# Re-ordering the start and the side work of the shared-expert blocks in a fused attention and MoE kernel

## The edit

At the end of the last expert job, "pair sums" moves from ahead of the job's gate products to behind the first half of its activation and behind the weight sums of block 0, and takes in the splits of two token sums ("pair highs"). "pair splits" (the other three) moves ahead of product 1 and `copy 1`. The weight sums of block 1 move behind the last job's down products. In every block the low parts of the four mixed weight sums (`low p`) are made by GpSimd and no longer by VectorE. The side jobs stand at other products: joins and finishes now follow products 1, 5, 6 (and 2, where a block has four), and no longer 3 and 4; `scale` may stand behind four products in place of two.

```diff
--- before.py
+++ after.py
@@ -416,7 +416,7 @@
                     split_gate(j + 5)
                 else:
                     mix(0, gate_end[w - 1])
-                    do("pair highs")
+                    do("pair sums")
 
     mul_end, act_end = {}, {}
 
@@ -502,12 +502,8 @@
     for j in range(JOBS):
         if j == JOBS - 3:
             do("fetch pair")
-        if j == JOBS - 2:
-            do("fetch tokens", 3, ("gate", 4 + j, "r", 0, 1), range(4))
         do("load down", j + 6)
         between = iter(())
-        if j == JOBS - 1:
-            do("pair sums")
         if ORDER[j] < FULL:
             rows_gate(j)
             if j < JOBS - 1:
@@ -516,12 +512,14 @@
             between = rows_and_weights(j)
             next(between)
             strip_gate(j)
+            if j == JOBS - 2:
+                do("fetch tokens", 3, row_left[1], range(4))
             for _ in range(3):
                 next(between)
         if j == JOBS - 1:
+            do("pair splits", gate_end[4 + j])
             first = block(0, (1, 2, 5, 6, 7, 3, 4))
             next(first)
-            do("pair splits", gate_end[4 + j])
         if j:
             rows_down(j - 1, between)
         if ORDER[j] >= FULL:
@@ -558,8 +556,8 @@
         yield
 
     next(first)
+    rows_down(JOBS - 1, among())
     mix(1, gate_end[4 + JOBS - 1])
-    rows_down(JOBS - 1, among())
     split_down(BASE + 1)
     do("load gate", BASE + 2)
     do("load down", BASE + 2)
@@ -568,13 +566,14 @@
     for _ in first:
         pass
 
-
-    side = {(1, 3): "j0", (1, 4): "j1", (2, 1): "j2", (2, 3): "j3", (2, 4): "j4", (3, 1): "j5", (3, 5): "f0", (3, 3): "j6", (3, 4): "j7",
-            (4, 1): "j8", (4, 5): "f1", (4, 3): "j9", (4, 4): "j10", (5, 1): "j11", (5, 5): "f2", (5, 3): "j12", (5, 4): "j13",
-            (6, 1): "j14", (6, 5): "f3", (6, 3): "j15", (6, 4): "f4", (7, 1): "f5", (7, 5): "f6", (7, 4): "f7"}
+    side = {1: (("join", 0), ("join", 1), ("join", 2)), 2: (("join", 3), ("join", 4), ("join", 5)),
+            3: (("join", 6), ("join", 7), ("finish", 0), ("finish", 1)), 4: (("join", 8), ("join", 9), ("finish", 2), ("finish", 3)),
+            5: (("join", 10), ("join", 11), ("join", 12)), 6: (("join", 13), ("join", 14), ("join", 15)),
+            7: (("finish", 4), ("finish", 5), ("finish", 6), ("finish", 7))}
     for b in range(1, 8):
         u = b // 2
         downs = pair_down(u - 1, 2 + b % 2) if u else iter(())
+        jobs = iter(side[b])
         for p in block(b, (1, 5, 6, 2, 7, 3, 4)):
             if p == 1 and b < 7:
                 do("mix sums", b + 1, mul_end[b - 1])
@@ -584,11 +583,11 @@
             if p == 2 and b < 7:
                 do("mix high sums", b + 1)
                 do("mix low", b + 1)
-            if p in (1, 3):
+            if p in (1, 6, 2, 3):
                 scale()
-            if (b, p) in side:
-                kind, i = side[b, p][0], int(side[b, p][1:])
-                (join if kind == "j" else finish)(i)
+                kind, i = next(jobs, (None, 0))
+                if kind:
+                    (join if kind == "join" else finish)(i)
             if p in (5, 2) or p in (3, 4) and b < 7:
                 next(downs, None)
         if b == 2:
@@ -1316,7 +1315,7 @@
                     elif p == 4:
                         e.wait_ge(*on("low", "m", b, 2))
                     else:
-                        e.wait_ge(*on("low", "m", b, 3))
+                        e.wait_ge(*on("low p", "m", b))
                     if b == 0:
                         e.wait_ge(*(on("low", "f", 2, 3) if name in ("B11", "B21") else on("low", "pair", name)))
                     if p == 6:
@@ -1613,8 +1612,6 @@
                                     ALU.subtract).then_inc(*mark("low", "m", b, 0))
                     e.wait_ge(*on("high", "m", b, 2))
                     e.tensor_tensor(mixed(GL, b, 2), quarter(3, b), mixed(GH, b, 2).bitcast(F32), ALU.subtract).then_inc(*mark("low", "m", b, 2))
-                    e.wait_ge(*on("high", "m", b, 3))
-                    e.tensor_tensor(mixed(GL, b, 3, 4), mixed(GL_, b, 3, 4), mixed(GH, b, 3, 4).bitcast(F32), ALU.subtract).then_inc(*mark("low", "m", b, 3))
                 elif step == "pair sums":
 
                     q1, q2 = pairs_[:, 0, :, :], pairs_[:, 1, :, :]
@@ -1629,10 +1626,8 @@
                     e.tensor_tensor(t2, r2, q1, ALU.subtract).then_inc(*mark("pair sum", 2))
                     e.wait_ge(*on("pair sum", 0))
                     e.tensor_tensor(q2, q2, q1, ALU.add).then_inc(*mark("pair sum", 4))
-                elif step == "pair highs":
-                    r1, r2 = XL1_[:, 0:2, :], XL1_[:, 2:4, :]
                     e.wait_ge(*on("high", "pair", "T3"))
-                    for name in ("T3", "B22"):
+                    for name in ("B22", "T3"):
                         e.tensor_tensor(tokens_of(name, True), r1 if name == "T3" else r2, tokens_of(name, False).bitcast(F32), ALU.subtract).then_inc(*mark("low", "pair", name))
                 elif step == "pair splits":
                     for name, raw in (("T1", pairs_[:, 0, :, :]), ("T2", xg_[:, 1, :, :]), ("T4", pairs_[:, 1, :, :])):
@@ -1881,8 +1876,8 @@
                     b, = a
                     e.wait_ge(*on("mixed", b, 4))
                     e.activation(mixed(GH, b, 3, 4), mixed(GL_, b, 3, 4), ACT.Copy).then_inc(*mark("high", "m", b, 3))
-                elif step == "pair highs":
-                    e.wait_ge(*on("pair sum", 2))
+                elif step == "pair sums":
+                    e.wait_ge(*on("pair sum", 3))
                     e.wait_ge(*on("gate", 4 + JOBS - 2, "r", 0, 1))
                     for name in ("B22", "T3"):
                         e.activation(tokens_of(name, False), XL1_[:, 0:2, :] if name == "T3" else XL1_[:, 2:4, :], ACT.Copy).then_inc(*mark("high", "pair", name))
@@ -2066,6 +2061,10 @@
                     e.tensor_tensor(s2, s1, quarter(0, b), ALU.subtract).then_inc(*mark("mixed", b, 2))
                     e.wait_ge(*on("mixed", b, 2))
                     e.tensor_tensor(s4, quarter(1, b), s2, ALU.subtract).then_inc(*mark("mixed", b, 4))
+                elif step == "mix low":
+                    b, = a
+                    e.wait_ge(*on("high", "m", b, 3))
+                    e.tensor_tensor(mixed(GL, b, 3, 4), mixed(GL_, b, 3, 4), mixed(GH, b, 3, 4).bitcast(F32), ALU.subtract).then_inc(*mark("low p", "m", b))
                 elif step == "recurrence over":
                     e.wait_ge(*on("lgcopy", 15))
                     e.wait_ge(*on("dma x1t3", 15))
```

## The program it belongs to

```python
probs = jax.nn.softmax(x @ w_gate, axis=-1)
topk_w, topk_ids = jax.lax.top_k(probs, 2)
gu = jnp.einsum('th,ehf->etf', x, w_gate_up)        # 2048 tokens, H=512, I_MOE=256
eo = jnp.einsum('eti,eih->eth', silu_and_mul(gu), w_down)
routed = jnp.einsum('te,eth->th', combine, eo)
shared = silu_and_mul(x @ w_sh_gate_up) @ w_sh_down  # I_SH=1024
x = layernorm(x + routed + shared)
```

## Baseline

| What | Value |
|---|---|
| time, median of 3 (lowest to highest) | 713.8 us (712.84 to 715.55) |
| profiled execution: its time, its span | 713.8 us, 711.6 us |
| TensorE busy over the span | 668.1 us (94%) |
| VectorE, ScalarE, GpSimd busy | 464.1, 317.6, 323.0 us |
| TensorE busy, 540 to 550 us; granted clock | 2.75 of 10 us; 0.92 |
| TensorE busy, 550 to 560 us; granted clock | 9.02 of 10 us; 0.57 |
| TensorE busy, 580 to 600 us; granted clock | 17.95 of 20 us; 0.91 |
| TensorE busy, 600 to 620 us; granted clock | 18.24 of 20 us; 1.00 |
| TensorE busy, 620 to 640 us; granted clock | 17.00 of 20 us; 0.91 |
| TensorE busy, 640 to 660 us; granted clock | 18.71 of 20 us; 1.00 |
| TensorE busy, 660 to 680 us; granted clock | 17.32 of 20 us; 0.91 |

### Profiler output for the unedited kernel

The page is one execution under the profiler, slowest core; times in us unless marked ns, Lnnn a source line. Parts: engine busy times, 40 slices in busy tenths (PEclk is TensorE's granted clock), DMA queues, the critical chain, the costliest instruction groups (busy, mean ns, idle before and its releaser), DMA issues.

```text
span 711.6 us, 16598 instructions
## 1 busy us (share of the span) xinstructions
PE 668.1 (94%) x6780; PEld 528.7 (74%) x6780; DVE 464.1 (65%) x783; ACT 317.6 (45%) x551; POOL 323.0 (45%) x340
## 2 busy tenths in 40 slices
PE   9999999999999999999999999999995889889893
PEld 7767777677777787878887888888874667667682
DVE  5874955958655453788765445445578468887866
ACT  5343543544555323411234566556674543334333
POOL 0656576687455420110043354435523454676524
PEclk9999999999999999999999999999999899999998
DMA  8213234143524250000625786666492245333213
GB/s 281 88 28 86 64 104 129 49 146 102 151 77 137 53 162 31 13 1 0 237 84 199 252 298 209 229 254 220 158 371 80 92 135 191 106 99 104 60 46 133
DMA packets 66576, 93.53 MB, mean 131 GB/s; under 512 B 17025, under 2 KB 32129, under 8 KB 66497
## 3 DMA queue, kind: packets, MB, share of 16 engines
q1 hardware_dynamic: 60816, 73.81, 31.0%
q0 software_dynamic: 5680, 18.62, 8.9%
HBM read 68.61 MB, written 23.79 MB: 130 GB/s over the span
## 4 chain that ended last, share of the span: by engine, by line
PE 55%; POOL 14%; DVE 13%; issue 12%; ACT 4%; DVEq 0%; POOLq 0%; ACTq 0%
PE bank L1197 6%; PE bank L1457 6%; PE zbank L1420 5%; PE wbank L1420 5%; PE bank L1346 5%; PE bank L1252 4%; PE zbank L1305 3%; PE wbank L1305 3%; POOL xg L2108 3%; PE zbank L1433 2%; PE bank L1305 2%; PE wbank L1231 2%; PE zbank L1215 2%; POOL za L2025 2%; DVE x L1720 1%
## 5 line engine op out<-in xcount | busy, mean ns | idle before, releaser
L2057 POOL TENSOR_TENSOR xl<-RAW,xh 128x1024 fp32r<-128x1024 f32 x23 | 55.9, 2432 | 132.0 <-ACT xh L1865 132.0
L2081 POOL DMA_INDIRECT xg<-x1d,idxu x39 | 42.1, 1079 | 70.8 <-DVE idxu L1005 41.2
L1940 ACT ACTIVATE ah<-sg 128x512 fp32r<-128x512 f32 x32 | 20.2, 632 | 102.1 <-DVE sg L1606 102.1
L2108 POOL DMA_INDIRECT xg<-yd,SI x32 | 34.2, 1069 | 34.8 <-DVE x L1720 28.8
L1346 PE MATMUL bank<-xh,ah 128*128 128x512 f32 x112 | 45.9, 410 | 2.8 <-DVE al L1662 1.1
L1197 PE MATMUL bank<-xh,GH 128*128 128x512 f32 x112 | 47.7, 426 | 0.8 <-DVE kS L1498 0.8
L1596 DVE TENSOR_TENSOR GL<-RAW,GH 128x1024 fp32r<-128x1024 f32 x34 | 40.9, 1224 | 10.7 <-ACT GH L1860 7.1
L1672 DVE TENSOR_TENSOR x<-bank,x 128x512 f32<-128x512 f32 x64 | 42.4, 681 | 7.0 <-PE bank L1346 6.9
L1346 PE MATMUL bank<-xl,ah 128*128 128x512 f32 x112 | 44.3, 396 | 0.0
L1197 PE MATMUL bank<-xl,GH 128*128 128x512 f32 x112 | 44.1, 394 | 0.2
L1346 PE MATMUL bank<-xh,al 128*128 128x512 f32 x112 | 44.2, 395 | 0.0
(11 more groups left out here) (364 smaller groups left out, 2050.6 us busy)
## 6 DMA issues: line engine op xcount, KB each, us to landing
RAW<-in_wgu SPq DMA_DIRECT2D x13, 1024.0 KB
yd<-RAW SPq DMA_DIRECT2D x39, 256.0 KB, 5.5
RAW<-in_wsgu SPq DMA_DIRECT2D x14, 512.0 KB
RAW<-in_wd SPq DMA_DIRECT2D x13, 512.0 KB
xr<-in_xT SPq DMA_DIRECT2D x16, 256.0 KB, 4.4
x<-in_xtok SPq DMA_DIRECT2D x16, 256.0 KB, 4.1
x1d<-x SPq DMA_DIRECT2D x16, 256.0 KB, 2.3
RAW<-in_wsd SPq DMA_DIRECT2D x8, 512.0 KB
```

Of the source, the lines that this page charges most:

```text
L2057: e.tensor_tensor(DL[:, w % 2, :, :], draw[:, raw_of(w), :, :], DH[:, w % 2, :, :].bitcast(F32), ALU.subtract).then_inc(*mark("low p", "d" ...
L2081: e.indirect_dma_start(place(s), None, x1d, bass.IndirectOffsetOnAxis(ap=idxu[:, LINES[s]:LINES[s] + 1], axis=0)).then_inc(*mark(f"dma xg{ ...
L2108: e.indirect_dma_start(xg[:, p, j, :], None, yd, bass.IndirectOffsetOnAxis(ap=SI[:, j, i:i + 1], axis=0)).then_inc(*mark(f"dma ya{p}", i, j))
```

## Forecast, written ahead of the run

The prediction took TensorE to bound this half of the kernel. Its terms summed as 713.8 - 8 - 2 - 0.8 + 1 = 704 us, 8 times in 10 between 699 and 710 us.

## Timing with the edit

The kernel now needs 0.61% more time.

The changed kernel took 718.42 us (median of 6 runs, 717.64 to 719.2), the kernel before 714.02 us beside it: a ratio of 1.0061, with a 95% interval of 1.0044 to 1.0078. It is slower by 0.6%, where 704 us was forecast. The profiled executions took 713.8 us before and 718.64 us after, with spans of 711.6 and 716.8 us.

What follows compares the result with a forecast made beforehand.

Steps and rivals of the forecast that it cites:

- The low part on VectorE holds `add 7` back: In six blocks product 4 waits 10.2 us for `add 7`; taking the low part off VectorE helps save 8 us.
- The joins end early, so GpSimd begins its sums with the block: In the blocks: joins no longer at products 3 and 4 let GpSimd's sums start earlier; counted within the 8 us saved.
- Steady work gives back 2 us of clock: In blocks with longer waits, clock 0.91 loses about 1.8 us per stretch, three stretches; steady work returns some 2 us.
- One norm leaves the tail: At the kernel's tail: one norm of 0.68 us goes away, saving 0.8 us with its small second step.
- The rearranged start costs about 1 us: At the seam: `copy 1` near 551 us, product 2 near 552 against 549.13; net about 1 us lost.
- The way to slower: GpSimd becomes the limit, products 5 and 6 wait in most blocks, product 2 at the seam 6 us late; 719 us.

## Looking back

### Why the prediction was wrong

The main cause: the change puts a third side job directly ahead of `add 7`, the addition on VectorE that product 4 of a block waits for. In four blocks that job is a join, which adds two expert rows to a token tile and has to wait until they are fetched. With the whole change in place and only the third joins of blocks 1, 2, 5 and 6 moved behind `add 7`, the kernel took 711.3 us, a ratio of 0.9939 in place of 1.0061: some 8.7 us back, twice the slowdown of 4.4 us.

The place does this harm together with the other move, the low part of each block's mixed weights (one subtraction of 128x1024) made by GpSimd. The low part on GpSimd alone made the kernel faster, a ratio of 0.9909 to the kernel before, and the new places alone left it as it was, 0.9989. The two together, without the rearranged start of block 0, took 1.0028, where the product of the two is 0.9898; the gap of 0.0130 is 9.3 us. Not all of the gap is a clash, since each move also removes waits for `add 7` that the other would have removed (4.4 us in blocks 3 and 4 of the kernel before, 0.9 with the new places alone, none with the low part alone). Measured directly, the new places cost 8.5 us where the low part is already on GpSimd (from 0.9909 to 1.0028).

How they clash. A join of tile i on VectorE lets GpSimd fetch tile i + 2, and that takes two issues (0.95 to 1.23 us each, 0.30 us apart) and some 2.7 us more from the end of the second issue (584.92 us in block 1) to the join's start (587.62). With three joins in one block, the third needs rows that are asked for only after the first. In block 1 of the changed kernel GpSimd had its four weight sums to finish first, to 582.29 us. VectorE stood idle for 3.85 us in front of that join, with `add 7` behind it. Then GpSimd started its low part (2.35 us) 0.2 us ahead of the join, and the join took 3.58 us in place of 1.60. TensorE waited 9.14 us for `add 7`, and its granted clock over 580 to 600 us was 0.74. The matmuls behind the wait lay 0.43 us apart (594.65, 595.08 us), and 0.23 us apart again from 597 us on. With the new places alone, and so the low part on VectorE, the same join waited 1.19 us and took 1.61, and product 4 waited 5.36 us: a loss too, but one that the later blocks won back.

The Trainium skill, "SBUF — State Buffer", section "SBUF: two separate sides", says that a VectorE operation with two SBUF inputs and a GpSimd operation that reads SBUF exclude each other for a whole instruction, and the one that starts first blocks the other. The trace agrees: a half join takes 0.75 us as a rule. When the join started at 587.62 us, GpSimd's low part still had 2.16 us to run, to 589.78; the longest half join took 2.92 us, which is 2.16 and 0.75 to within 0.01 us.

Point by point:

- The low part on VectorE holds `add 7` back, and taking it off saves 8 of 10.2 us. Right in mechanism, too large. Alone it cut the waits for `add 7` to 0.3 us, but 3.7 us came back as waits of TensorE for the low part that GpSimd now makes, and the waits for the activation's low part rose by 2.9 us. With the clock's share the time fell by 6.5 us, where the sum had 8 and 2.
- The joins end early, so GpSimd begins its sums with the block. This is the step that failed. The description of the change took the third job to stand behind product 6. It stands behind product 2, next to `add 7`. And no term of the sum priced the wait of a third join for rows fetched in the same block, nor the low part running beside it. The waits for `add 7` went to 16.1 us where 2.2 were left in the forecast. The first join of block 1 was no better off: it waited 4.39 us for its rows, and product 3 behind it 3.19 us.
- Steady work gives back 2 us of clock. It did where work was steady: with the low part alone on GpSimd the granted clock from 580 to 680 us was 0.98 in place of 0.95. In the whole change it was 0.93, and 0.74 from 580 to 600 us, around the wait of 9.1 us.
- One norm leaves the tail, 0.8 us. Wrong. From product 4 of block 7 to the end it is 26.2 us before and after (685.39 to 711.6, 690.63 to 716.8). The norm moved from 690.15 us, behind the second activation step of block 7 on VectorE, to 693.43 us, ahead of it, and nothing was gained.
- The rearranged start costs about 1 us, with `copy 1` near 551 us. Nearly right for block 0: the copy began at 552.66 us and product 4 came 0.6 us late. A later effect was missed: GpSimd's low part for block 1 sat 8.3 us waiting for ScalarE, and the first fetch behind it began at 573.22 us in place of 569.92. What the start costs in all was not settled. With it put back the kernel took a ratio of 1.0028 in place of 1.0061. Adding it to the new places alone moved the ratio from 0.9989 to 0.997, and adding it to the low part alone from 0.9909 to 0.9932. In all three pairs the intervals overlap.
- The way to slower named 719 us, near the 718.4 measured, through products 5 and 6 waiting for GpSimd in most blocks. The number fits by luck, since the path was another: product 4 waited, in two blocks above all, and from 620 to 640 us, when GpSimd was busier than in any other stretch of the blocks (17.95 of 20 us), TensorE ran without a stop. A chance of 0.05 for a slowdown was far too low.

### What to carry to other kernels

In this kernel a side job that waits for a transfer was better placed behind the operation that the bounding engine waits for than ahead of it (8.7 us for four joins). For another kernel: find for each such job when its transfer can be issued, add issue and landing, and compare with its new place in the queue. Two moves that are good or neutral alone can meet in one queue, so a change of several parts is best priced in pairs: here the low part's move alone made the kernel 0.9% faster, and the parts together made it 0.6% slower. Read the condition that hands out the jobs to the end, since here one slot, behind product 2 or behind product 7, was worth 8.7 us.

### What the runs showed of the hardware that was not expected

The two moved pieces slow each other. The shortest, median and longest instruction of the join line in the changed kernel (ns) are:

```profile
L1715 DVE SCALAR_TENSOR_TENSOR x<-xg,WW,x x32: 734/752/2916, 578.1 to 674.8; 128x512 f32<-128x512 f32 x32
```

The longest, 2916 ns, is about one half join (752 ns) and what was left of a GpSimd low part of 2.35 us. Over all 32 half joins the busy time was 31.7 us in the changed kernel and 26.3 us in the same kernel with the low part on VectorE, so moving 1.22 us of work per block off VectorE lengthened its joins by 5.4 us in all. The longer joins did not make a kernel slow by themselves: with the low part alone on GpSimd they took 31.4 us, the longest again 2916 ns, and that was the fastest kernel of all, at 708.4 us. They cost time where `add 7` stood behind them. Nor is the low part the only thing that does it: in the kernel before one join (589.61 us) took 3.60 us beside GpSimd's weight sums.

The slow clock came with the longer waits. After the wait of 9.14 us the matmuls were 0.43 us apart for some 4.5 us, after that of 4.61 us for some 3.5 us, and after that of 2.14 us (676.90) they were 0.23 us apart from the start. In the kernel before, waits of 2.61 and 2.69 us were soon followed by matmuls 0.43 us apart as well.
